# Bidirectional Mamba block with FFN on 8 cores: large loads issued one at a time, FFN weights in ten pieces, C's rows stored in load order

## The chip, the cores and the metric

The kernel runs as one program on all 8 cores of a Trainium2 chip, four cores on each of two dies. Each core has TensorE (PE), VectorE (DVE), ScalarE (ACT), GpSimd (POOL) and SyncE (SP), which here only issues DMAs. The metric is the device time in microseconds (us) of the slowest core.

## What is computed

The input is 16 sequences of 256 tokens with 128 channels, in float32. Two residual steps follow each other: a normalised bidirectional Mamba block (two directions of 256 inner channels, 16 states each), and a normalised gated FFN of width 512 with two hidden layers. In short, per sequence:

```python
def mamba(x, ...):                       # once forward, once on the flipped sequence
    xi, z = split(x @ in_w.T)
    u = silu(conv1d(xi, conv_w) + conv_b)
    dt, B, C = split(u @ xproj_w.T)      # 8, 16 and 16 columns
    delta = softplus(dt @ dt_w.T + dt_b)
    h[t] = exp(delta[t] * A) * h[t-1] + delta[t] * B[t] * u[t]      # for each channel and state
    y[t] = (h[t] * C[t]).sum(states) + u[t] * Dp
    return (y * silu(z)) @ out_w.T
x = x + layernorm(block(layernorm(x)))   # block: both directions, joined, projected, normalised
h = silu(lin(xn, w1)) * lin(xn, w2)      # xn = layernorm(x)
h = gelu(lin(h, h1)); h = gelu(lin(h, h2))
x = x + layernorm(lin(h, w3))
```

## The kernel before

Each core takes two sequences, s = 0 and 1, and has its own copy of the weights in DRAM. For each engine a list of step names (ORDER) sets the order of its instructions; engines meet by semaphores only. A step such as f1:bt1 belongs to stream f1 (the front part of sequence 1), b0 to b2 are the back parts with the FFN.

The recurrence is cut into tiles of (sequence, group q of 128 inner channels, stretch of tokens), and each tile into NR = 4 units u of 32 channels x 4 values of j on the 128 partitions, with the 4 states k beside each other in the free dimension. For a unit, ScalarE makes `decay` (L661, exp of delta times A), TensorE makes `dbu` (L960), VectorE runs the `scan` (L895), and GpSimd multiplies with C (`prod`, L521). After four units TensorE adds up the states (`sums`, L973 and L979) and VectorE applies the gate (`gate`, L826). Units 0 to 15 are sequence 0, of 256 tokens; units 16 to 23 are the first half of sequence 1, direction 0, of 128 tokens, and before each of their products GpSimd keeps the last state (L519). A unit's scan needs its decay and its dbu; TensorE has two dbu buffers, so a dbu waits for the scan two units earlier.

Delta and C lie by channel or state on partitions, and a unit needs them repeated. So SyncE takes them through DRAM. `dstore` (L409) stores delta in four DMAs, and `rep` n (L421) loads tile n's delta rows four times, each DMA 128 KB onto 32 partitions (pieces of 4 KB), into one of NREP = 2 buffers; it waits for the store and for the decays that free the buffer. `c` (L393) stores the 16 rows of C of a sequence and direction in one DMA, `cl` (L400) loads them in four of 128 KB, each with rows of 1 KB repeated over 32 partitions. rep4 is for units 16 to 19, rep5 for units 20 to 23, cl01 (sequence 0, direction 1) for the products from unit 8, cl10 for those from unit 16.

The FFN weights are loaded by SyncE too: h2 (1 MB) behind c00, w1 and w2 (256 KB each) behind affine, h1 (1 MB) behind rep4. Affine is three loads of one row of 512 B, each repeated over 128 partitions. SyncE issues all its DMAs in the order of its list and waits only where a step needs data or a free buffer, so loads without such a wait go out at once, behind whatever is in flight. TensorE waits for all FFN weights at the first step of b0:a.

Of the kernel before, what the change touches and what calls it, by code (L numbers as in the profile page):

```python
# [17 lines left out]
ALL_SEQS, L, C = 16, 256, 128  # L18
SEQS = ALL_SEQS // CORES
DI, NS, RANK, TAPS = 256, 16, 8, 4  # L20
# [4 lines left out]
NJ, DW = 4, 32  # L25
NK = NS // NJ
NR = 128 // DW
HL = L // 2
HT = HID // 128
# [9 lines left out]
NREP = 2  # L39
# [10 lines left out]
def steps(text):  # L50
    return text.split()
# [65 lines left out]
    "sp": steps("c00 ffn_h2 cl00 dstore01 rep1 dstore02 c01 rep2 cl01 affine ffn_in rep3 c10 dstore10 rep4 ffn_h1 c11 "  # L117
                 "rep5 cl10 dstore12 cl11 rep6 rep7 rep8 rep9 out0 out1 out2"),
}
PE_ORDER = ORDER["pe"]  # L120
WARM = 5
# [101 lines left out]
def build(nc, x, w, out):  # L223
    f32 = mybir.dt.float32
    ALU, ACT, AX = mybir.AluOpType, mybir.ActivationFunctionType, mybir.AxisListType

    c_dram = nc.dram_tensor("c_rows", (SEQS, 2, NS, L), f32).ap()
    delta_dram = nc.dram_tensor("delta_rows", (SEQS, NQ, DW, NR, L), f32).ap()
    x_seq = x.rearrange("s (h p) c -> s p h c", p=128)
    out_seq = out.rearrange("s (h p) c -> s p h c", p=128)  # L230
# [1 line left out]
    with ExitStack() as ctx:  # L232
        def sb(name, shape, dtype=f32):
            return ctx.enter_context(nc.sbuf_tensor(name, shape, dtype))

        def sem(name):
            return ctx.enter_context(nc.semaphore(name))
# [14 lines left out]
        XD = sb("x_dbl", [128, SEQS, 2, L])  # L252
# [26 lines left out]
        w1T, w2T = sb("w1_t", [128, HID]), sb("w2_t", [128, HID])  # L279
        h1T, h2T = sb("h1_t", [128, HT, HID]), sb("h2_t", [128, HT, HID])  # L280
# [71 lines left out]
        w_front, w_comb, w_w3, w_affine, w_ffn = (sem(n) for n in ("w_front", "w_comb", "w_w3", "w_affine", "w_ffn"))  # L352
# [9 lines left out]
        rep_in = [sem(f"rep_in{i}") for i in range(NREP)]  # L362
        delta_out = [{g[0]: sem(f"delta_out{s}_{g[0]}") for g in GROUPS[s]} for s in range(SEQS)]
        c_out = [[sem(f"c_out{s}_{d}") for d in range(2)] for s in range(SEQS)]
        c_in = [[sem(f"c_in{s}_{d}") for d in range(2)] for s in range(SEQS)]
# [20 lines left out]
        @block.sync  # L386
        def _(sp):
            def load(dst, src, s_):
                sp.dma_start(dst, src).then_inc(s_, 16)

            def c_store(s, d):
                done(sp, "act", f"f{s}:xd{d}")
                sp.dma_start(c_dram[s, d], XD[RANK + NS:RANK + 2 * NS, s, d, :]).then_inc(c_out[s][d], 16)  # L393

            def c_load(s, d):

                sp.wait_ge(c_out[s][d], 16)
                for j in range(NJ):
                    rows = c_dram[s, d].rearrange("(m j) l -> j m l", j=NJ)[j:j + 1]
                    sp.dma_start(CR[DW * j:DW * (j + 1), s, d, :, :],  # L400
                                 rows.to_broadcast([DW, NK, L])).then_inc(c_in[s][d], 16)

            def delta_store(s, g):

                group = [t for t in GROUPS[s] if t[0] == g][0]
                q = slice(g, group[-1] + 1)
                done(sp, "dve" if s == 0 and g < DT else "pool", f"f{s}:mark{g}")
                for r in range(NR):
                    sp.dma_start(delta_dram[s, q, :, r].rearrange("q p l -> p q l"),  # L409
                                 DEL[DW * r:DW * (r + 1), s, q, :]).then_inc(delta_out[s][g], 16)  # L410

            def rep_load(n):

                s, q, _, _ = TILES[n]
                group = [g for g in GROUPS[s] if q in g][0]
                sp.wait_ge(delta_out[s][group[0]], 16 * NR)
                if n >= NREP:

                    sp.wait_ge(dA_ready, (n - NREP + 1) * NR)
                for j in range(NJ):  # L420
                    sp.dma_start(REP[DW * j:DW * (j + 1), n % NREP, :, :],  # L421
                                 delta_dram[s, q]) \
                        .then_inc(rep_in[n % NREP], 16)

            load(XT[:, 0, :, :], x_seq[0], x_in[0])
            load(n_in[:, 0, :], w["in_t"][:, 0, 0:DI], w_in[0])
            load(tap_rows[:, :], w["taps"].rearrange("a d (k c) -> (a d k) c", k=TAPS), w_taps)
            load(cols[:, :], w["columns"], w_cols)
            sp.wait_ge(padded, 2)
            load(xpT[:, :, 0:RANK + 2 * NS], w["xproj_t"], w_front)  # L430
            load(dtT[0:RANK, :, :], w["dt_t"], w_front)
            load(AR[:, :, :], w["a_log"], w_alog)
            load(n_in[:, 1, :], w["in_t"][:, 1, 0:DI], w_in[1])
            load(XT[:, 1, :, :], x_seq[1], x_in[1])
            load(zT[:, :, :].rearrange("p (d t) c -> p d (t c)", d=2), w["in_t"][:, :, DI:2 * DI], w_z)
            load(n_out, w["out_w"], w_comb)
            load(PT, w["proj_t"], w_comb)
            load(w3row[:, :], w["w3_s"].to_broadcast([128, C]), w_w3)
            load(w3T[:, :, :], w["w3_t"], w_w3)
            def out_store(b):  # L440
                s, ts = BACKS[b]
                done(sp, "dve", f"b{b}:res_d")
                t = slice(ts[0], ts[-1] + 1)
                sp.dma_start(out_seq[s][:, t, :], X1[:, s, t, :]).then_inc(out_done, 16)

            def take(step):
                if step == "affine":
                    load(lnw[:, :], w["ln_w"].to_broadcast([128, C]), w_affine)
                    load(lnb[:, :], w["ln_b"].to_broadcast([128, C]), w_affine)
                    load(pb[:, :], w["proj_b"].to_broadcast([128, C]), w_affine)  # L450
                elif step == "ffn_in":
                    load(w1T[:, :], w["w1_t"], w_ffn)
                    load(w2T[:, :], w["w2_t"], w_ffn)
                elif step == "ffn_h1":
                    load(h1T[:, :, :], w["h1_t"], w_ffn)
                elif step == "ffn_h2":
                    load(h2T[:, :, :], w["h2_t"], w_ffn)
                elif step[:3] == "rep":
                    rep_load(int(step[3:]))
                elif step[:3] == "out":  # L460
                    out_store(int(step[3:]))
                else:
                    {"c": c_store, "cl": c_load, "dstore": delta_store}[step[:-2]](int(step[-2]), int(step[-1]))

            for step in ORDER["sp"]:
                take(step)
            sp.wait_ge(out_done, 16 * len(BACKS))
# [441 lines left out]
        def _(pe):  # L909
# [73 lines left out]
            def take(step):  # L983
# [7 lines left out]
                if step == "taps":  # L991
# [3 lines left out]
                    for t in range(DT):  # L995
                        n = 2 * TAPS
# [12 lines left out]
                s = int(st[1])  # L1009
                n = int(name[-1]) if name[-1].isdigit() else None  # L1010
# [51 lines left out]
                elif kind == "in":  # L1062
                    d, t = n // DT, n % DT
# [21 lines left out]
                    pe.wait_ge(gated, (NQ, len(TILES) - 2, len(TILES))[s])  # L1085
                    i_ = combine(s, [1], False, True) if s == 2 else combine(s, range(NQ), True, True)
                elif kind in ("a", "b"):
                    pe.wait_ge(w_ffn, 64)
                    done(pe, "act", f"{st}:xT")
                    if s == 2:  # L1090

# [82 lines left out]
```

## Time and profile before

| | before |
|---|---|
| median of 3 runs | 181.46 us (181.34 to 183.14) |
| the profiled execution's own time | 182.04 us |
| its span on the slowest core (5) | 180.3 us |
| spans of the 8 cores | 172.8 to 180.3 us |
| busy on core 5: PE, DVE, ACT, POOL | 147.0, 135.8, 127.4, 89.9 us |
| data queue q1 | 9408 packets, 12.55 MB, 27.0% of 16 engines' span |
| instruction queue q8 | 27 packets, 0.44 MB |

A busy share is the time in which an engine had an instruction running, over the span of that core. "issue" as the reason of an idle time means that the profile shows nothing that the engine waited for. The span runs from the first to the last instruction of a core; the own time of the execution is 1.8 us longer.

### The profile page before, as it was taken

The page shows a single profiled execution, that of the slowest core. Times are in us where ns is not written, and L with a number is a line of the kernel's source. Part 1 is how long each engine was busy: PE and PEld are TensorE (multiplying, and loading weights), DVE is VectorE, ACT ScalarE, POOL GpSimd, SP SyncE. Part 2 cuts the span into 40 slices and gives each one's busy share as a digit, 9 for nine tenths or more (in the row PEclk, how much of TensorE's full clock was granted, in tenths as well). Part 3 has the DMA queues.
Part 4 walks back from the last instruction along what each step waited for, and adds up shares of the span by engine and source line. Part 5 has one row for each costly group of instructions (what it writes and reads, how often), then busy time and mean ns, then how long its engine had stood idle before and what let it go on. Part 6 is the DMA issues. An engine that isn't in the chain of part 4 may idle for free.

```text
span 180.3 us, 7871 instructions; the slowest of 8 cores (172.8 to 180.3 us)
## 1 busy us (share of the span) xinstructions
PE 147.0 (82%) x3404; PEld 116.5 (65%) x3404; DVE 135.8 (75%) x233; ACT 127.4 (71%) x297; POOL 89.9 (50%) x80
## 2 busy tenths in 40 slices
PE   7984499879950899765399796889999999999990
PEld 7863377646640776534348564646678789999990
DVE  2799989999993499995248999999989882602134
ACT  3337766999999378956407999989976578087560
POOL 6000206339599078895470779879926820210002
PEclk9999969999997599999759999999999999999999
DMA  3663911502445400289551333003000000000001
GB/s 70 122 176 105 214 42 35 119 5 62 140 114 173 96 7 4 58 208 293 127 148 45 93 105 109 20 4 120 4 2 4 4 0 0 4 0 2 4 0 58
DMA packets 9443, 13.05 MB, mean 72 GB/s; under 512 B 2288, under 2 KB 7480, under 8 KB 9152
## 3 DMA queue, kind: packets, MB, share of 16 engines
q1 hardware_dynamic: 9408, 12.55, 27.0%
q8 instruction: 27, 0.44, 1.0%
q14 instruction: 8, 0.07, 0.2%
HBM read 11.29 MB, written 1.25 MB: 70 GB/s over the span
## 4 chain that ended last, share of the span: by engine, by line
PE 40%; DVE 13%; issue 8%; ACT 3%; DVEq 0%; ACTq 0%
PE bank L1101 12%; DVE prod L895 8%; PE dbu L960 7%; PE y L979 5%; PE bank L1094 3%; PE dbu L1101 3%; ACT decays L661 3%; PE y L973 2%; PE bank L1060 2%; PE bank L1107 1%; DVE b_on_diagonals L807 1%; DVE normed L712 1%; PE y L1101 1%; PE bank L933 1%; PE dbu L1094 1%
## 5 line engine op out<-in xcount | busy, mean ns | idle before, releaser
L521 POOL TENSOR_TENSOR prod<-prod,c_rep 128x1024 f32<-128x1024 f32 (+1 forms) x38 | 74.6, 1980 | 19.9 <-DVE prod L895 18.6
L895 DVE TENSOR_TENSOR_SCAN prod<-decays,dbu 128x1024 f32<-128x1024 f32 (+1 forms) x32 | 63.3, 2006 | 12.0 <-PE dbu L960 9.8
L661 ACT ACTIVATE decays<-delta_rep,a_rep 128x256 f32<-128x256 f32 (+1 forms) x144 | 53.2, 449 | 5.9 <-DMA delta_rep<-delta_rows 3.6
L960 PE MATMUL dbu<-b_on_diagonals,du_t 64*32 64x128 f32 x2048 | 41.5, 291 | 11.0 <-issue 5.8
L960 PEld LDWEIGHTS dbu<-b_on_diagonals,du_t 64*32 64x32 f32 x2048 | 31.6, 112 | 20.5 <-issue 10.9
L476 POOL TENSOR_TENSOR rstd<-var_eps,minus_half 128x1 f32<-128x1 f32 (+1 forms) x9 | 5.2, 580 | 50.4 <-DVE var_eps L705 50.4
L548 ACT ACT_TABLE_LOAD x20 | 25.7, 1283 | 1.1 <-PEq L1163 0.7
L1101 PE MATMUL bank<-ffn_of_sequence,h_t 128*128 128x128 f32 (+1 forms) x128 | 22.5, 329 | 0.0
L1101 PEld LDWEIGHTS bank<-ffn_of_sequence,h_t 128*128 128x128 f32 x128 | 19.1, 191 | 2.2 <-issue 0.6
L979 PE MATMUL y<-prod,fold 128*32 128x256 f32 (+1 forms) x320 | 17.4, 359 | 2.5 <-issue 1.7
L979 PEld LDWEIGHTS y<-prod,fold 128*32 128x32 f32 x320 | 10.1, 117 | 8.5 <-issue 3.8
L625 ACT ACTIVATE du_t<-bank 128x512 f32<-128x512 f32 x8 | 4.7, 588 | 12.9 <-PE bank L1060 12.9
L888 DVE TENSOR_TENSOR_SCAN prod<-decays,state_between_stretches,dbu 128x128 f32<-128x128 f32 x32 | 12.5, 455 | 0.4 <-ACT decays L661 0.4
L794 DVE SCALAR_TENSOR_TENSOR u<-bank,tap_columns,u 128x255 f32<-128x255 f32 (+2 forms) x24 | 11.6, 482 | 0.9
L691 DVE BATCH_NORM_STATS2 stats<-bank 128x6 f32<-128x128 f32 x15 | 4.0, 290 | 9.4 <-PE bank L1107 8.1
L1060 PE MATMUL bank<-ident,du 128*32 128x128 f32 x256 | 9.0, 285 | 2.2 <-DVE du L773 2.0
L1060 PEld LDWEIGHTS bank<-ident,du 128*32 128x32 f32 x256 | 7.1, 115 | 4.4 <-DVE du L773 2.1
L807 DVE TENSOR_TENSOR b_on_diagonals<-two_small_idents,bank 128x2048 f32<-128x2048 f32 x4 | 9.1, 2268 | 0.0
L647 ACT ACTIVATE ffn_of_sequence<-bank,columns 128x256 f32<-128x256 f32 (+1 forms) x8 | 2.8, 419 | 8.3 <-PE bank L1101 8.3
L485 POOL TENSOR_TENSOR du<-delta,u 128x512 f32<-128x512 f32 x3 | 3.8, 1272 | 9.3 <-DVE delta L770 9.3
L1050 PE MATMUL bank<-xproj_t,u 128*32 128x8 f32 x256 | 3.2, 179 | 5.3 <-issue 4.5
L661 ACT ACTIVATE decays<-bank,a_rep 128x256 f32<-128x256 f32 x16 | 6.1, 489 | 2.0 <-PE bank L1040 2.0
(116 smaller groups left out, 207.4 us busy)
## 6 DMA issues: line engine op xcount, KB each, us to landing
delta_rep<-delta_rows SPq DMA_DIRECT2D x36, 128.0 KB, 3.0
h_t<-in_h_t_dram SPq DMA_DIRECT2D x2, 1024.0 KB, 8.4
c_rep<-c_rows SPq DMA_DIRECT2D x16, 128.0 KB, 5.2
w_t<-in_w_t_dram SPq DMA_DIRECT2D x3, 256.0 KB, 8.1
delta_rows<-delta SPq DMA_DIRECT2D x12, 64.0 KB, 2.1
x_tok<-in_x_dram SPq DMA_DIRECT2D x2, 128.0 KB, 3.0
in_t<-in_in_t_dram SPq DMA_DIRECT2D x2, 128.0 KB, 2.7
z_t<-in_in_t_dram SPq DMA_DIRECT2D x1, 256.0 KB, 6.7
```

Of the source, the lines that this page charges most:

```text
L521: nc.gpsimd.tensor_tensor(state(u), state(u), CR[:, s, d, :, l:l + n], ALU.mult).then_inc(pool_prod_ready, 1)
L548: nc.scalar.add_instruction(mybir.InstLoadActFuncSet(act_func_set_id=TABLES[of], name=nc.get_next_instruction_name(), engine=nc.scalar.eng ...
L661: i_ = act_fn(decays(u)[:, n * k:n * (k + 1)], delta_, ACT.Exp, scale=AR[:, NR * q + r, k:k + 1])
L794: i_ = nc.vector.scalar_tensor_tensor(u_[:, to], x_[:, of], tap_cols[:, t, d, k:k + 1], u_[:, to], ALU.mult, ALU.add)
L807: nc.vector.tensor_tensor(DG[:, n, :, :, :].rearrange("p g m t -> p (g m) t"), eyes[:, :].rearrange("p (a t) -> p a t", a=1).to_broadcast(by),
L888: i_ = nc.vector.tensor_tensor_scan(state(u)[:, k, :], decays(u)[:, t], dbu(u)[:, t], HS[:, NR * q + r, k:k + 1], ALU.mult, ALU.add)
L895: nc.vector.tensor_tensor_scan(h_, a_, b_, 0.0, ALU.mult, ALU.add).then_inc(scan_done, 1)
L960: i_ = mm(o, DUT[rows, q, g, DW * r:DW * (r + 1)], DG[rows, d, g, j:NS // 2:NJ, :], start=True, stop=True)
L979: i_ = mm(Y[DW * r:DW * (r + 1), 0, 0:n], fold[:, :], part(PR[:, i % 2, r, :, :], n)[:, k, :], start=False, stop=(k == NK - 1))
L1060: i_ = mm(o[DW * i:DW * (i + 1), 128 * g:128 * (g + 1)], DU[:, n, GT * g + DW * i % GT:][:, 0:DW], ident[:, :], start=True, stop=True)
L1094: i_ = mm(o, {"a": w1T, "b": w2T}[kind][:, 128 * n:128 * (n + 1)], X2T[:, BACKS[int(step[1])][0], columns(step)], start=True, stop=True)
L1101: i_ = mm(o, w_[:, k, 128 * n:128 * (n + 1)], src[:, k, columns(step)], start=(k == 0), stop=(k == HT - 1))
```

## The change

SyncE gets a rule: each `rep`, each `cl` and each piece of the FFN weights waits until the one of these before it has landed (one_at_a_time). The DMAs of one step go out together. Affine, the stores and the loads at the start are not under the rule. The FFN weights become ten pieces of 256 KB: ffn0 and ffn1 are w1 and w2, ffn2 to ffn5 the four slices of h1, ffn6 to ffn9 those of h2. C's rows lie in DRAM in the order in which a load reads them, so a load reads pieces of 4 KB; for that, each store of C becomes four DMAs of four rows.

```diff
-    "sp": steps("c00 ffn_h2 cl00 dstore01 rep1 dstore02 c01 rep2 cl01 affine ffn_in rep3 c10 dstore10 rep4 ffn_h1 c11 "
-                 "rep5 cl10 dstore12 cl11 rep6 rep7 rep8 rep9 out0 out1 out2"),
+    "sp": steps("c00 cl00 ffn0 ffn1 ffn2 dstore01 rep1 ffn3 dstore02 c01 rep2 cl01 affine rep3 c10 ffn4 ffn5 ffn6 ffn7 "
+                 "ffn8 ffn9 dstore10 rep4 c11 rep5 cl10 dstore12 cl11 rep6 rep7 rep8 rep9 out0 out1 out2"),
...
-    c_dram = nc.dram_tensor("c_rows", (SEQS, 2, NS, L), f32).ap()
+    c_dram = nc.dram_tensor("c_rows", (SEQS, 2, NJ, NK, L), f32).ap()
...
             def c_store(s, d):
                 done(sp, "act", f"f{s}:xd{d}")
-                sp.dma_start(c_dram[s, d], XD[RANK + NS:RANK + 2 * NS, s, d, :]).then_inc(c_out[s][d], 16)
+                for m in range(NK):
+                    sp.dma_start(c_dram[s, d, :, m], XD[RANK + NS + NJ * m:RANK + NS + NJ * (m + 1), s, d, :]) \
+                        .then_inc(c_out[s][d], 16)
 
             def c_load(s, d):
 
-                sp.wait_ge(c_out[s][d], 16)
+                sp.wait_ge(c_out[s][d], 16 * NK)
+                one_at_a_time(c_in[s][d], 16 * NJ)
                 for j in range(NJ):
-                    rows = c_dram[s, d].rearrange("(m j) l -> j m l", j=NJ)[j:j + 1]
+                    rows = c_dram[s, d, j:j + 1]
...
                     sp.wait_ge(dA_ready, (n - NREP + 1) * NR)
+                one_at_a_time(rep_in[n % NREP], 16 * NJ * ((n + 1) // NREP))
                 for j in range(NJ):
...
+            in_flight = []
+
+            def one_at_a_time(landed, count):
+
+                if in_flight:
+                    sp.wait_ge(*in_flight.pop())
+                in_flight.append((landed, count))
+
+            def ffn_load(i):
+
+                one_at_a_time(w_ffn, 16 * (i + 1))
+                if i < 2:
+                    load((w1T, w2T)[i][:, :], w[("w1_t", "w2_t")[i]], w_ffn)
+                else:
+                    k = (i - 2) % HT
+                    load((h1T, h2T)[(i - 2) // HT][:, k, :], w[("h1_t", "h2_t")[(i - 2) // HT]][:, k, :], w_ffn)
...
-                elif step == "ffn_in":
-                    load(w1T[:, :], w["w1_t"], w_ffn)
-                    load(w2T[:, :], w["w2_t"], w_ffn)
-                elif step == "ffn_h1":
-                    load(h1T[:, :, :], w["h1_t"], w_ffn)
-                elif step == "ffn_h2":
-                    load(h2T[:, :, :], w["h2_t"], w_ffn)
+                elif step[:3] == "ffn":
+                    ffn_load(int(step[3:]))
...
-                    pe.wait_ge(w_ffn, 64)
+                    pe.wait_ge(w_ffn, 16 * (2 + 2 * HT))
```

On SyncE's list, the first place is that of rep2, cl01 and affine, ahead of the end of sequence 0's loads. Before, it reads (delta_rep loads are rep steps, c_rep loads are cl steps, w_t is w1 and w2, lnw, lnb and proj_b_rows are affine):

```order
L393 DMA c_rows<-x_dbl 16x256
L421 DMA delta_rep<-delta_rows 32x1024 x4
L400 DMA c_rep<-c_rows 32x4x256 x4
L389 DMA lnw<-in_ln_w_dram 128x128
L389 DMA lnb<-in_ln_b_dram 128x128
L389 DMA proj_b_rows<-in_proj_b_dram 128x128
L389 DMA w_t<-in_w_t_dram 128x512 x2
L421 DMA delta_rep<-delta_rows 32x1024 x4
```

Now the same place reads (h_t is a piece of h1 or h2):

```order
L394 DMA c_rows<-x_dbl 4x256 x4
L425 DMA delta_rep<-delta_rows 32x1024 x4
L403 DMA c_rep<-c_rows 32x1024 x4
L389 DMA lnw<-in_ln_w_dram 128x128
L389 DMA lnb<-in_ln_b_dram 128x128
L389 DMA proj_b_rows<-in_proj_b_dram 128x128
L425 DMA delta_rep<-delta_rows 32x1024 x4
L394 DMA c_rows<-x_dbl 4x256 x4
L389 DMA h_t<-in_h_t_dram 128x512 x6
```

w1 and w2 have left their place between affine and rep3, and six pieces stand behind c10. The second place is what follows there, dstore10 to cl10. Before, on SyncE:

```order
L409 DMA delta_rows<-delta 32x2x256 x4
L421 DMA delta_rep<-delta_rows 32x1024 x4
L389 DMA h_t<-in_h_t_dram 128x2048
L393 DMA c_rows<-x_dbl 16x256
L421 DMA delta_rep<-delta_rows 32x1024 x4
L400 DMA c_rep<-c_rows 32x4x256 x4
```

And now:

```order
L412 DMA delta_rows<-delta 32x2x256 x4
L425 DMA delta_rep<-delta_rows 32x1024 x4
L394 DMA c_rows<-x_dbl 4x256 x4
L425 DMA delta_rep<-delta_rows 32x1024 x4
L403 DMA c_rep<-c_rows 32x1024 x4
```

The 1 MB load of h1 has left the place behind rep4; dstore10, whose rows are the first of both, now has six weight pieces ahead of it on SyncE. The lists of the other engines are as before.

## Rows read from the trace of the kernel before

**Rows 1.** The list of cores: span, mean granted clock.

```profile
core 0: 172.8 us, clock 0.969
...
core 5: 180.3 us, clock 0.951
```

**Rows 2.** Core 5, TensorE: timeline (start, us, instructions, idle before), one window.

```profile
59.44 3.23 PE L960 MATMUL dbu<-b_on_diagonals,du_t 64*32 64x128 f32 x108 [5.25 <-issue]
...
88.41 0.33 PE L1050 MATMUL bank<-xproj_t,u 128*32 128x8 f32 x10 [4.52 <-issue]
...
91.40:94.60 3.20, 3.20 (x40) 0.55 0.63 182
```

**Rows 3.** Core 5, VectorE: timeline.

```profile
61.10 2.29 DVE L895 TENSOR_TENSOR_SCAN prod<-decays,dbu 128x1024 f32<-128x1024 f32 x1 [5.42 <-PE dbu L960]
...
89.95 2.33 DVE L895 TENSOR_TENSOR_SCAN prod<-decays,dbu 128x512 f32<-128x512 f32 x2 [3.31 <-PE dbu L960]
...
102.60 1.21 DVE L895 TENSOR_TENSOR_SCAN prod<-decays,dbu 128x512 f32<-128x512 f32 x1
```

**Rows 4.** Core 5, DMA view of 46.5 to 56.5, then of 56.5 to 58 us.

```profile
q1 hardware_dynamic: 928, 0.86, 30.6%
issues: line engine op xcount, KB each, median us to landing
...
proj_b_rows<-in_proj_b_dram SPq DMA_DIRECT2D x1, 64.0 KB, 9.7
...
q8 instruction: 1, 0.02, 3.8%
```

**Rows 5.** Core 5, DMA view of 79.5 to 85, then of 85 to 87 us.

```profile
q1 hardware_dynamic: 389, 1.59, 100.9%
...
q8 instruction: 1, 0.02, 4.0%
```

**Rows 6.** Core 5, SyncE: timeline of its DMA issues.

```profile
16.18 1.90 SPq L400 DMA_DIRECT2D c_rep<-c_rows  x4
...
31.83 1.70 SPq L421 DMA_DIRECT2D delta_rep<-delta_rows  x4
40.24 2.56 SPq L409 DMA_DIRECT2D delta_rows<-delta  x4
42.84 0.44 SPq L393 DMA_DIRECT2D c_rows<-x_dbl  x1
...
71.40 2.48 SPq L409 DMA_DIRECT2D delta_rows<-delta  x4
75.22 1.71 SPq L421 DMA_DIRECT2D delta_rep<-delta_rows  x4
```

**Rows 7.** Core 5, DMA view: landings of issues at 0.7, at 13.8 and from 97.5.

```profile
x_tok<-in_x_dram SPq DMA_DIRECT2D x1, 128.0 KB, 2.4
...
h_t<-in_h_t_dram SPq DMA_DIRECT2D x1, 1024.0 KB, 7.5
...
delta_rep<-delta_rows SPq DMA_DIRECT2D x4, 128.0 KB, 2.7
```

**Rows 8.** Core 5, ScalarE: timeline at decay16.

```profile
82.58 1.28 ACT L661 ACTIVATE decays<-delta_rep,a_rep 128x128 f32<-128x128 f32 x4 [3.62 <-DMA delta_rep<-delta_rows]
```

**Rows 9.** Core 5, GpSimd: timeline, products 16 and 19.

```profile
89.33 0.19 POOL L519 COPY state_between_stretches<-prod 128x4 f32<-128x4 f32 x1 [1.18 <-DMA c_rep<-c_rows]
89.60 1.27 POOL L521 TENSOR_TENSOR prod<-prod,c_rep 128x512 f32<-128x512 f32 x1
...
99.04 1.28 POOL L521 TENSOR_TENSOR prod<-prod,c_rep 128x512 f32<-128x512 f32 x1
```

**Rows 10.** Core 0, TensorE: timeline at the second pause.

```profile
81.02 0.33 PE L1050 MATMUL bank<-xproj_t,u 128*32 128x8 f32 x10 [3.83 <-issue]
```

**Rows 11.** SyncE: timeline at dstore02, core 0, then core 1.

```profile
39.60 2.54 SPq L409 DMA_DIRECT2D delta_rows<-delta  x4
...
41.59 2.26 SPq L409 DMA_DIRECT2D delta_rows<-delta  x4
```

## Prediction

> **What bounds the kernel now.** I read the list of cores first, then the timelines of TensorE and VectorE, then the DMA view over short windows, and last SyncE's timeline. The cores differ by 7.5 us although all run the same program on equal shares [rows 1], so something random costs the slow ones time. The chain of waits on the page begins with "issue" and names no culprit, so I looked for TensorE's own pauses. On core 5, the slowest, TensorE stops twice with nothing that it waits for: 5.25 us before 59.44, in the middle of a group of dbu matmuls, and 4.52 us before 88.41, in the middle of the f1:bt1 matmuls [rows 2]. VectorE pays for both, 5.42 us at 61.10 and 3.31 us at 89.95 [rows 3]. Behind the second pause TensorE ran its sums (91.4 to 94.6) at a granted clock of 0.55, so mostly at the lower level, 1.2 GHz [rows 2].
>
> What ends the pauses is in the DMA view. Queue q8 loads instructions, 16 KB at a time. From 46.5 to 56.5 us it moved nothing, while thirteen loads were issued on q1 (cl01, affine, w1 and w2, rep3); one q8 packet ran between 56.5 and 58, and TensorE went on at 59.44 [rows 4]. From 79.5 to 85 again nothing on q8 beside 1.59 MB on q1 (the 1 MB h1 load, rep5, cl10); one packet between 85 and 87, and TensorE went on at 88.41 [rows 5]. So I read the pauses as TensorE out of instructions, with its fetch standing behind data loads that were already queued. The fastest core has the second pause too, 3.83 us [rows 10].
>
> The second thing to see is what SyncE's loads are waited for. decay16 waited 3.62 us for rep4, and product 16 on GpSimd 1.18 us for cl10 [rows 8, 9]. These two are the only loads of the middle part with no slack.
>
> **The change, part by part.** Four times c_store becomes four DMAs: 3 more at 0.44 us of SyncE each [rows 6], 1.3 us a time. For c00, c10 and c11 they are hidden (c10 and c11 lie in the flights of rep3 and rep4); c01 stands ahead of rep2. c_load keeps its four DMAs and bytes, in 4 KB pieces as the delta_rep loads have them; the trace has no such c load, and I price it as a rep load. The 2 MB of h weights leave the places behind c00 and rep4, w1 and w2 leave the place behind affine. That takes the backlog away in which both fetches stood: at either place at most 512 KB are in flight now, so a fetch should wait 0 to 2 us, not 5 or 6.
>
> What the change adds is a chain on SyncE: each large load waits until the one before has landed, and everything behind it on SyncE waits too. A group of four takes 1.3 us to its last issue and 2.7 us more to land, 4.0 us [rows 6, 7]. A single 256 KB piece is not in the trace. Bounds: 2.4 us (128 KB alone) and 4.0 us (512 KB as a group); the 1 MB load landed in 7.5 us, which gives 3.1 us by a straight line between 128 KB and 1 MB [rows 7]. I take 2.8 us, under the line since part of the 7.5 us was behind a store.
>
> On core 5: c01 starts at 42.84 as before [rows 6] and takes 1.8, so rep2 starts at 44.6 and lands at 48.6, cl01 at 52.6, rep3 at 56.6. The three affine broadcasts go out unguarded just ahead of rep3; they were slow before, the last landed after 9.7 us [rows 4], 5.7 more than a group. I give rep3 1.4 us for them (bounds 0 and 5.7), since w1 and w2 are no longer beside them: 58.0. Six pieces follow ahead of dstore10. The sixth is issued at 58.0 + 5 x 2.8 = 72.0, so dstore10 starts at 72.4. It was 71.40 before, when it waited for its data; without the first pause the data would be ready some 5 us earlier, so here SyncE itself becomes what is late. dstore10 to rep4 took 3.8 us [rows 6]: rep4 starts at 76.2 and lands at 80.2 (decay16 started at 82.58 [rows 8]). rep5 and cl10 are chained behind it: cl10 lands at 88.2, against 89.3 before. Then GpSimd does products 16 to 19, 1.5 us each [rows 9], to 94.1. Before, product 19 ended at 100.3, because scan19 was late behind the second pause; now scan19 is done by about 92 and the queue of products is the later. From the end of product 19 to scan22 it was 2.3 us [rows 3, 9] (sums4, dbu22), so scan22 starts at 96.4 instead of 102.60, 6.2 us earlier, and behind that nothing changes. Core 5 would have 180.3 - 6.2 = 174.1.
>
> The cores lose less to chance then, and the slowest is the one that starts late: core 1 is at dstore02 1.35 us later than core 5 (41.59 against 40.24) [rows 6, 11]. So the slowest core has 175.4. The profiled execution's own time is 182.04, 1.8 above its span: 177.2. (Its time lies 0.6 above the median of 181.46; I leave that, as the slowest core is no longer the same one.)
>
> What hides the other pieces: ffn0 to ffn2 run between cl00 (16.18) and rep1 (31.83); cl00's group and three pieces take 4.0 + 8.4 us of those 15.7. ffn3 runs between rep1 and dstore02, where SyncE had 6.7 us idle (33.53 to 40.24) for a landing of 2.7 and a piece [rows 6]. If that cover went, each piece would cost its 2.8 us.
>
> DMA: Bandwidth & Descriptors (the Trainium skill), section Bandwidth, speaks against the change: it wants 1 MiB or more in a DMA, because each pays about 2 us whatever its size. By its formula a 256 KB piece would be 2.6 us, an estimate, and the sum 176.2. The rows agree in kind: 2.4 us for 128 KB against 7.5 for eight times as much.
>
> **Rivals.** *All of the gain comes.* Pieces take 2.4 us (-2.0) and affine costs rep3 nothing (-1.4); VectorE's own work then bounds. Core 0, with a second pause of 3.83 us, has 172.8 [rows 1, 10]; less 3 us of it, plus 2.0 us for core 1, which comes to dstore02 that much later [rows 11], plus 1.8 gives 173.6. Time 173.6 to 176. For it: a load in a quiet stretch lands in 2.4 to 2.7 us [rows 7]. Against it: twelve loads stand in a row from rep2 to cl10, and each has to be quick.
>
> *The pauses stay.* The fetch may be late for a reason other than the queue, or the unguarded affine loads may do it: q8 stood still while they were the bulk of what was in flight. Then VectorE still loses most of 5.4 + 3.3 us, and cl10 is no earlier: 180 to 183, no change that can be told. A rule points there: by the section on queues, rings and completion order of the same page of the Trainium skill, an engine goes round between the queue rows packet by packet, so that a fetch never stands behind a row's whole backlog. The windows of rows 4 and 5 speak against it.
>
> *Slower: the six pieces hold up dstore10.* With all eight cores loading at once a piece may take as long as the group, 4.0 us and more. Each 0.1 us adds 0.5 us to rep4, decay16 and cl10; at 4.0 us a piece the sum is 183.2, 1% over before, and beyond it slower. A long affine delay (5.7 us) would do two thirds of the same alone. For it: in the full queue of before the last affine row took 9.7 us [rows 4]. Against it: full queues are what the change ends.
>
> **How the numbers follow.** A difference under about 1% can't be told from none here. Forecast (one-at-a-time chain gives part back, 176 to 179.6) 0.43, all of the gain 0.19, pauses stay 0.24, slower 0.14. So faster by over 1% is 0.62, within 1% 0.24, slower 0.14. The range from 173.0 to 183.0 leaves out the slower case and a little of the case of the full gain.
>
> **What would show it.** Right: no TensorE pause on "issue" over 2.5 us on any core; SyncE's waits led by h_t landings between 58 and 72, dstore10 issued within 1 us of the last piece and later than its data; GpSimd waiting for c_rep near 88; spans of the cores within 3 us. Wrong: a pause left near 55 to 60 (then affine is the cause); pieces over 3.5 us; POOL not waiting for c_rep, which would mean that VectorE bounds the stretch and the time is nearer to 174.

## The result, and the profile after

| | after |
|---|---|
| median of 4 runs | 189.29 us (186.96 to 190.08) |
| before, on the same chip | 181.59 us; ratio 1.033, 95% interval 1.026 to 1.041 |
| the profiled execution's own time | 186.96 us |
| its span on the slowest core (1) | 185.2 us; the 8 cores 181.6 to 185.2 us |
| busy on core 1: PE, DVE, ACT, POOL | 149.4, 136.3, 127.4, 90.0 us |
| data queue q1 | 8736 packets, 12.55 MB, 24.7% |
| instruction queue q8 | 27 packets, 0.44 MB |

The change makes the kernel 3.3% slower; 177.2 us was forecast, and the range ended at 183.0. The engines do the same work as before. The profiled execution was the quickest of the four: its own time is 4.9 us above that of the profile before (182.04), where the medians are 7.7 us apart, so the rows below account for 4.9 us, and no trace shows the rest. Some executions of every kernel here run longer, with a lower granted clock on one die; the ratios leave them out, except that of g3 below, whose four executions were all of that kind, and f1, f3, e3 and g3 were profiled in such an execution, so their rows serve for the order of the waits. The cores did come closer together (3.6 us apart, 7.5 before [rows 1]), but at the slow end:

```profile
core 1: 185.2 us, clock 0.933
...
core 5: 185.1 us, clock 0.926
core 6: 181.6 us, clock 0.953
```

I follow core 5, as the prediction did. Its SyncE, in the timeline of DMA issues (start, us, instructions), answers to [rows 6]:

```profile
42.08 1.47 SPq L394 DMA_DIRECT2D c_rows<-x_dbl  x4
43.66 1.69 SPq L425 DMA_DIRECT2D delta_rep<-delta_rows  x4
48.60 2.46 SPq L403 DMA_DIRECT2D c_rep<-c_rows  x4
...
53.43 1.72 SPq L425 DMA_DIRECT2D delta_rep<-delta_rows  x4
...
62.02 16.82 SPq L389 DMA_DIRECT2D h_t<-in_h_t_dram  x6
78.89 3.83 SPq L412 DMA_DIRECT2D delta_rows<-delta  x4
85.47 1.70 SPq L425 DMA_DIRECT2D delta_rep<-delta_rows  x4
...
93.83 1.69 SPq L403 DMA_DIRECT2D c_rep<-c_rows  x4
```

rep2 and cl01 go out as worked out. From rep3 on each row is later than forecast: the first piece at 62.02 (58.0), dstore10 at 78.89 (72.4), rep4 at 85.47 (76.2). The view of waits sums up SyncE's part on this core (engine, line, waited for: us in total, times, longest):

```profile
SPq L389 <- DMA h_t<-in_h_t_dram: 14.7, 5, 3.4
...
SPq L389 <- DMA delta_rep<-delta_rows: 7.5, 2, 5.4
```

Five waits of 3 us for pieces, and one of 5.4 us for rep3. The timelines of ScalarE (decay16, [rows 8]), GpSimd (product 16, [rows 9]), VectorE (scan16 and scan22, [rows 3]) and TensorE ([rows 2]) show who waits for that:

```profile
89.56 1.28 ACT L677 ACTIVATE decays<-delta_rep,a_rep 128x128 f32<-128x128 f32 x4 [12.34 <-DMA delta_rep<-delta_rows]
```

```profile
99.34 0.19 POOL L535 COPY state_between_stretches<-prod 128x4 f32<-128x4 f32 x1 [4.21 <-DMA c_rep<-c_rows]
```

```profile
90.87 1.22 DVE L911 TENSOR_TENSOR_SCAN prod<-decays,dbu 128x512 f32<-128x512 f32 x1 [10.59 <-ACT decays L677]
...
107.30 1.22 DVE L911 TENSOR_TENSOR_SCAN prod<-decays,dbu 128x512 f32<-128x512 f32 x1 [2.16 <-PE dbu L976]
```

```profile
59.77 1.07 PE L1076 MATMUL bank<-ident,du 128*32 128x128 f32 x12 [2.97 <-issue]
...
82.02 0.27 PE L1066 MATMUL bank<-xproj_t,u 128*32 128x8 f32 x10 [1.46 <-issue]
...
92.14 1.11 PE L976 MATMUL dbu<-b_on_diagonals,du_t 64*32 64x128 f32 x32 [9.27 <-DVE prod L911]
```

Read from the bottom up: TensorE's second pause is down to 1.46 us from 4.52 [rows 2], as the change wants it, and nothing comes of it. From 82.87 us, right behind it, TensorE stands still for 9.27 us behind a scan that stands behind decay16, and decay16 stands 12.34 us behind rep4. The first pause is still there, 2.97 us (3.29 on core 1). The page's chain (of core 1), which began with "issue" before, now has the loads in second place:

```profile
PE 37%; DMA 26%; DVE 16%; SPq 9%; issue 7%; POOL 4%; DVEq 0%
```

scan22 starts 4.7 us later than before (107.30 against 102.60 [rows 3]) and the span of core 5 is 4.8 us longer: nearly all that core 5 loses in this profile, it loses ahead of scan22.

### The profile page after: what moved, and what is told of

The parts are those of the page before. It is cut to its first block, busy times and chain, and to the rows that moved or that the text cites. A ratio compares the mean times of both kernels' runs of the same rounds, so it can differ in the third digit from the quotient of the medians.

```text
span 185.2 us, 7893 instructions; the slowest of 8 cores (181.6 to 185.2 us)
## 1 busy us (share of the span) xinstructions
PE 149.4 (81%) x3404; PEld 117.4 (63%) x3404; DVE 136.3 (74%) x233; ACT 127.4 (69%) x297; POOL 90.0 (49%) x80
## 2 busy tenths in 40 slices
DMA packets 8771, 13.05 MB, mean 70 GB/s; under 512 B 2384, under 2 KB 5528, under 8 KB 8736
## 3 DMA queue, kind: packets, MB, share of 16 engines
q1 hardware_dynamic: 8736, 12.55, 24.7%
## 4 chain that ended last, share of the span: by engine, by line
PE 37%; DMA 26%; DVE 16%; SPq 9%; issue 7%; POOL 4%; DVEq 0%
PE bank L1117 12%; DMA h_t<-in_h_t_dram 9%; DMA delta_rep<-delta_rows 7%; DVE prod L911 6%; PE dbu L976 6%; DMA c_rep<-c_rows 5%; PE bank L1110 3%; PE dbu L1117 3%; POOL prod L537 3%; SPq L425 2%; PE y L995 2%; DMA in_t<-in_in_t_dram 2%; SPq L412 2%; DVE u L810 2%; SPq L389 2%
## 5 line engine op out<-in xcount | busy, mean ns | idle before, releaser
L911 DVE TENSOR_TENSOR_SCAN prod<-decays,dbu 128x1024 f32<-128x1024 f32 (+1 forms) x32 | 63.3, 2008 | 16.9 <-ACT decays L677 9.7
L976 PE MATMUL dbu<-b_on_diagonals,du_t 64*32 64x128 f32 x2048 | 39.9, 285 | 14.3 <-DVE prod L911 13.2
L976 PEld LDWEIGHTS dbu<-b_on_diagonals,du_t 64*32 64x32 f32 x2048 | 30.4, 110 | 23.7 <-DVE prod L911 17.0
L995 PE MATMUL y<-prod,fold 128*32 128x256 f32 (+1 forms) x320 | 18.5, 378 | 1.9 <-POOL prod L537 1.9
L1076 PE MATMUL bank<-ident,du 128*32 128x128 f32 x256 | 10.6, 306 | 5.5 <-issue 3.3
L1076 PEld LDWEIGHTS bank<-ident,du 128*32 128x32 f32 x256 | 8.1, 123 | 8.0 <-issue 4.9
L501 POOL TENSOR_TENSOR du<-delta,u 128x512 f32<-128x512 f32 x3 | 3.8, 1273 | 18.5 <-DVE delta L786 18.5
L989 PE MATMUL y<-u,d_diag 128*32 128x256 f32 (+1 forms) x80 | 6.4, 396 | 1.5 <-DVE silu_z L842 1.4
```

The source lines that it names most:

```text
L911: nc.vector.tensor_tensor_scan(h_, a_, b_, 0.0, ALU.mult, ALU.add).then_inc(scan_done, 1)
L976: i_ = mm(o, DUT[rows, q, g, DW * r:DW * (r + 1)], DG[rows, d, g, j:NS // 2:NJ, :], start=True, stop=True)
L989: mm(Y[c, 0, 0:n], DD[:, q, c], U[:, s, q, l:l + n], start=True, stop=False)
L995: i_ = mm(Y[DW * r:DW * (r + 1), 0, 0:n], fold[:, :], part(PR[:, i % 2, r, :, :], n)[:, k, :], start=False, stop=(k == NK - 1))
L1076: i_ = mm(o[DW * i:DW * (i + 1), 128 * g:128 * (g + 1)], DU[:, n, GT * g + DW * i % GT:][:, 0:DW], ident[:, :], start=True, stop=True)
```

## The experiments

The theory to test: SyncE's chain of waits sets the end, through dstore10, rep4 and cl10 (A). Its rivals: the C part costs something; the data rate, not the waiting, makes the pieces long; the pauses matter more than the chain. All kernels ran 3 rounds beside the kernel before. This table holds for every run what core 5's timelines show (starts in us) and the median, with the ratio to before and its interval. Each letter is a set that ran together. The kernel before had a median of 183.0 us beside the e set, 183.25 beside f and 183.61 beside g, so kernels of different sets are compared by their ratios. The rows are one core of one execution, and the median is that of the slowest core: core 5 of e1 has a span of 169.9 us, where its core 6 has 179.5.

| | dstore10 | decay16 | product 16 | scan22 | span, core 5 | median, ratio |
|---|---|---|---|---|---|---|
| before | 71.40 | 82.58 | 89.33 | 102.60 | 180.3 | 181.46 |
| after | 78.89 | 89.56 | 99.34 | 107.30 | 185.1 | 189.29, 1.033 (1.026 to 1.041) |
| e1 C part alone | 66.02 | 76.41 | 83.33 | 92.59 | 169.9 | 181.1, 0.989 (0.982 to 0.996) |
| e2 six pieces unguarded | 68.22 | 82.14 | 89.66 | 97.92 | 177.4 | 180.18, 0.986 (0.981 to 0.991) |
| e3 six pieces late | 66.54 | 75.16 | 84.51 | 93.69 | 184.8 | 192.96, 1.049 (1.038 to 1.060) |
| e4 before, weights early | 73.16 | 82.54 | 88.86 | 99.88 | 178.5 | 182.4, 0.994 (0.989 to 0.999) |
| f1 affine early | 78.83 | 89.92 | 99.58 | 108.28 | 186.0 | 191.15, 1.053 (1.037 to 1.068) |
| f2 three pieces for six | 69.24 | 79.84 | 89.40 | 97.28 | 175.1 | 181.97, 1.004 (0.996 to 1.012) |
| f3 spread, affine early | 68.38 | 77.72 | 87.48 | 95.59 | 173.8 | 178.45, 0.982 (0.976 to 0.988) |
| f4 before, affine early | 66.22 | 75.22 | 83.22 | 94.31 | 173.0 | 183.99, 1.014 (0.998 to 1.029) |
| g1 spread, affine first | 66.92 | 75.64 | 84.65 | 92.55 | 171.3 | 176.38, 0.960 (0.952 to 0.967) |
| g2 no waits | 68.91 | 80.16 | 86.78 | 95.31 | 173.8 | 180.23, 0.979 (0.970 to 0.989) |
| g3 spread, one at a time | 66.96 | 75.94 | 92.78 | 101.93 | 181.8 | 187.85, 1.022 (1.013 to 1.030) |
| g4 before, affine first | 67.48 | 77.30 | 85.65 | 97.01 | 175.1 | 180.56, 0.981 (0.975 to 0.987) |

In every row but e3's the span less scan22 is 77.3 to 79.9 us. So for core 5 the question is when scan22 starts.

**e1, the C part alone**, in the kernel before:

```diff
-                sp.dma_start(c_dram[s, d], XD[RANK + NS:RANK + 2 * NS, s, d, :]).then_inc(c_out[s][d], 16)
+                for m in range(NK):
+                    sp.dma_start(c_dram[s, d, :, m], XD[RANK + NS + NJ * m:RANK + NS + NJ * (m + 1), s, d, :]) \
+                        .then_inc(c_out[s][d], 16)
```

> The kernel before with the part on C alone: the DRAM layout in load order and four stores of C instead of one. Loads of the FFN weights as before, no one-at-a-time rule. Theory A (the loss comes from SyncE's chain of waits: six pieces and a slow rep3 stand ahead of dstore10, which decay16 and product 16 hang on): this part adds 1.3 us of SyncE ahead of rep2 and nothing else on the path, so 181 to 183 us, within 1% of before. Theory B (stores of C in four, or repeated 4 KB reads of one row, are themselves slow, so that cl01 and what is behind it lands late): 184 us or more.

181.1 us, 1.1% under before. Whatever the three more DMAs per store cost, the layout with them is no slower as a whole; this half of the change is not the cause.

**e2, the six middle pieces without a wait**, else as after:

```diff
-                one_at_a_time(w_ffn, 16 * (i + 1))
+                if i < 4:
+                    one_at_a_time(w_ffn, 16 * (i + 1))
```

> The changed kernel, but the six pieces ffn4 to ffn9 go out at once behind c10, with no wait before them and none by rep4 on them. All else as changed. Theory A (SyncE held up by waits): dstore10 starts when its data are there, near 68 to 71 us instead of 78 to 81, and the time falls to 178 to 182 us. Theory C (the data rate is what delays dstore10 and rep4, whoever waits): the six pieces still take until about 80 us to land, rep4 lands no earlier than 86, and the time stays at 186 or more. TensorE's pause near 58 to 62 should grow by some us in both, as 1.5 MB stand ahead of its fetch.

SyncE on core 1, and TensorE's pauses on core 5:

```profile
56.85 3.74 SPq L389 DMA_DIRECT2D h_t<-in_h_t_dram  x6
66.03 2.02 SPq L412 DMA_DIRECT2D delta_rows<-delta  x4
70.88 1.70 SPq L425 DMA_DIRECT2D delta_rep<-delta_rows  x4
```

```profile
60.70 1.07 PE L1077 MATMUL bank<-ident,du 128*32 128x128 f32 x12 [2.53 <-issue]
68.52 0.63 PE L1067 MATMUL bank<-xproj_t,u 128*32 128x8 f32 x53 [2.44 <-issue]
72.63 1.07 PE L977 MATMUL dbu<-b_on_diagonals,du_t 64*32 64x128 f32 x54 [2.23 <-issue]
```

With the waits of the six pieces taken out 9.1 us of the time come back by the medians (4.7% by the ratios), and the kernel is 1.4% faster than before. The time is in the range that A gave, 178 to 182 us. This is the run that shows A. The pieces in bulk bring pauses back (2.44 and 2.23 us here; the longest are on other cores, 4.60 us on core 0, 4.86 on core 3 and 5.69 on core 2), which the waits had prevented, at a far higher price:

```profile
67.18 0.93 PE L1067 MATMUL bank<-xproj_t,u 128*32 128x8 f32 x53 [5.69 <-issue]
```

**e3, the six pieces behind rep6 to rep8**, one at a time:

```diff
-... rep3 c10 ffn4 ffn5 ffn6 ffn7 ffn8 ffn9 dstore10 rep4 c11 rep5 cl10 dstore12 cl11 rep6 rep7 rep8 rep9
+... rep3 c10 dstore10 rep4 c11 rep5 cl10 dstore12 cl11 rep6 ffn4 rep7 ffn5 ffn6 rep8 ffn7 ffn8 ffn9 rep9
```

> The changed kernel with the six pieces ffn4 to ffn9 moved behind cl11, between rep6 and rep9, where SyncE waits for decays anyway. One at a time as changed. Theory A: dstore10 near 68 to 71 us, rep4 4 to 5 us later, decay16 near 78 to 80, second pause of TensorE 1 to 2 us; 175 to 179 us. The first pause (near 58 to 62) stays, as affine is where it was. Theory B or C: 184 us or more.

The middle is 13.6 us earlier than after (scan22 at 93.69), as A said. But the forecast of the time, 175 to 179 us, failed by 14 us, since all of it is lost again, as TensorE on core 1 shows at the first step of b0:a:

```profile
133.20 3.45 PE L1110 MATMUL bank<-x_t,w_t 128*128 128x256 f32 x8 [14.36 <-DMA h_t<-in_h_t_dram]
```

TensorE wanted the weights at 118.8 us (133.20 - 14.36); on the other cores it waited 9.1 to 13.2 us for them. In this order and one at a time the pieces come too late. f3 and g1 below put four of the six behind rep6 and rep7 without waits.

**e4, before with all four weight loads behind cl00, without waits.**

```diff
-... c00 ffn_h2 cl00 dstore01 ... affine ffn_in rep3 c10 dstore10 rep4 ffn_h1 c11 ...
+... c00 cl00 ffn_h2 ffn_in ffn_h1 dstore01 ... affine rep3 c10 dstore10 rep4 c11 ...
```

> The kernel before, with its own four loads of FFN weights (2.5 MB) moved to the place behind cl00, all at once and without waits; C as before. The middle part then has no weight load at all. If the fetches of TensorE stood behind the weight loads, both pauses of before shrink: the second to 1 to 2 us, the first to what affine alone makes, 2 to 3 us; 175 to 178 us. If the fetch is late for another reason, the pauses stay and the time is 180 to 182. The rival price: rep1 or an early fetch stands behind 2.5 MB between 18 and 29 us, which would show as a pause of up to 3 us there.

TensorE on core 1:

```profile
29.41 0.67 PE L960 MATMUL dbu<-b_on_diagonals,du_t 64*32 64x128 f32 x13 [2.86 <-issue]
59.06 2.38 PE L960 MATMUL dbu<-b_on_diagonals,du_t 64*32 64x128 f32 x84 [2.82 <-issue]
...
88.12 0.26 PE L1050 MATMUL bank<-xproj_t,u 128*32 128x8 f32 x10 [2.17 <-issue]
```

The pause moved with the bulk: 4.24 us near 87 on this core before, 2.17 now, and a new one at 29.41. The pause near 59 stays although w1 and w2 have left its place; what is still there is affine. The time is within 1% of before: the second pause shrank as forecast for a fetch that stands behind the weight loads, to 2.60 us at most on all cores, but the 175 to 178 us that went with it did not come.

**f1, after with affine behind cl00**, and **f4, the same move in the kernel before:**

```diff
-... c00 cl00 ffn0 ffn1 ... rep2 cl01 affine rep3 ...
+... c00 cl00 affine ffn0 ffn1 ... rep2 cl01 rep3 ...
```

> The changed kernel with the affine parameters loaded behind cl00 (where no group or piece waits behind them) instead of behind cl01. Everything else of SyncE's chain is as in the changed kernel. Theory A (the waits of SyncE's chain set the end, and rep3 is slow because the affine load's repeated rows lie beside it): rep3 to ffn4 takes about 4.2 us instead of 5.6 to 8.6, all that is behind it on SyncE (the pieces, dstore10, rep4, cl10) moves up by 1.5 to 4 us, and the pause of TensorE near 60 to 62 us, 2.1 to 3.4 us in the changed kernel, is under 1 us; time 185 to 187 against 189.3. Theory B (rep3 is slow for another reason, its place beside c_rep group 1 for one): rep3 still takes 5.5 us or more, and the time is 188 to 190.

> The kernel before with only the affine parameters moved behind cl00. It tells what makes TensorE's first pause (3 to 5 us near 59 us in the kernel before). Theory A (affine's rows, moved slowly, hold the instruction fetch): the pause falls to under 1.5 us and the time by 1 to 3 us, to 178 to 180. Theory D (the 1 MB FFN load or rep3 beside it holds the fetch): the pause stays above 2.5 us and the time at 181 to 183.

TensorE of f1 on core 1, then of f4 on core 1; neither has a pause on "issue" above 1.1 us between 50 and 66 us:

```profile
30.99 0.67 PE L976 MATMUL dbu<-b_on_diagonals,du_t 64*32 64x128 f32 x13 [3.09 <-issue]
```

```profile
30.63 0.67 PE L960 MATMUL dbu<-b_on_diagonals,du_t 64*32 64x128 f32 x13 [4.03 <-issue]
```

The landings of affine in f4, core 1 (DMA view from 18.5 to 29 us: KB each, us to landing):

```profile
lnw<-in_ln_w_dram SPq DMA_DIRECT2D x1, 64.0 KB, 8.1
lnb<-in_ln_b_dram SPq DMA_DIRECT2D x1, 64.0 KB, 8.2
proj_b_rows<-in_proj_b_dram SPq DMA_DIRECT2D x1, 64.0 KB, 9.0
```

The pause follows affine from 59 to 31 us, in both kernels. Not on every core: on core 5 of f4, where the rows landed in 5.1 to 5.7 us, there is none at either place, and cores 2, 4 and 6 of f4 keep one of 2.25 to 2.70 us between 55 and 60 us, where w1, w2 and rep3 still go out together. Both forecasts of the time failed, for a reason that the first one has in it: the waiting is only moved. In f1 the loads of w1 and w2 now stand behind the slow rows (9.0 us for the two issues on core 1, 3.1 in after), rep3 starts 3.2 us later on core 5, and what rep3 then saves (61.43 - 56.60 = 4.8 us to the first piece, 8.6 in after) is used up.

**f2, three pieces of 512 KB for six of 256 KB**, each waited for:

```diff
-... c10 ffn4 ffn5 ffn6 ffn7 ffn8 ffn9 dstore10 ...
+... c10 ffn4 ffn5 ffn6 dstore10 ...
```

> The changed kernel with its six middle FFN pieces as three of 512 KB, each still awaited by SyncE: the same bytes with three waits instead of six. Theory A (each wait costs a fixed part, about 2.3 us of a 3.3 us piece): the stretch from the first piece to dstore10 goes from 16.8 to 17.8 us down to 12.5 to 13.5, dstore10 and all behind it come 4 to 5 us earlier, and the time is 184 to 186. Theory C (the pieces take long because the queue moves the bytes at that rate): the stretch stays at 16.5 us or more and the time at 188 to 190.

```profile
61.68 7.52 SPq L389 DMA_DIRECT2D h_t<-in_h_t_dram  x3
69.24 1.86 SPq L412 DMA_DIRECT2D delta_rows<-delta  x4
74.70 3.04 SPq L425 DMA_DIRECT2D delta_rep<-delta_rows  x4
```

The same 1.5 MB are issued over 7.5 us instead of 16.8 on core 5. Two waits of 3.8 us stand where five of 3.4 us stood: twice the bytes cost 0.4 us more (1.3 on core 1, where it is 9.78 / 2 against 17.79 / 5). Worked out so for each of the eight cores, 2.0 to 3.0 us of a 256 KB piece are fixed. The time fell by 7.3 us by the medians (2.9% by the ratios); I had expected 4, and counted three intervals where there are two. The data rate as the cause is out.

**g3, every wait kept, the six pieces spread one by one between the groups:**

```diff
-... c10 ffn4 ffn5 ffn6 ffn7 ffn8 ffn9 dstore10 rep4 c11 rep5 cl10 dstore12 cl11 rep6 rep7 rep8 rep9 ...
+... c10 ffn4 dstore10 rep4 ffn5 c11 rep5 ffn6 cl10 ffn7 dstore12 cl11 rep6 ffn8 rep7 ffn9 rep8 rep9 ...
```

> The changed kernel, every wait kept, with the six middle pieces spread one by one between the groups (behind c10, rep4, rep5, cl10, rep6 and rep7) and the affine where it was. Theory A (what costs is that SyncE stands still six times in a row ahead of dstore10): dstore10 is issued within 5 us of c10 or when its data is ready, near 70 us, rep4 near 76, each further group 3 us later than without pieces; time 180 to 183. Rival: one at a time is too slow wherever the pieces stand, since groups and pieces together fill SyncE; then waits move to rep6 to rep8 and the time is 185 or more.

ScalarE on core 5, at the first decay for rep6:

```profile
105.92 6.52 ACT L677 ACTIVATE decays<-delta_rep,a_rep 128x256 f32<-128x256 f32 x16 [14.95 <-DMA delta_rep<-delta_rows]
```

The rival was right. dstore10 and decay16 are early (66.96, 75.94), but a group and a piece one after the other take 8.4 us, and the waits turn up at cl10 (10.32 us) and rep6 (14.95 us). One at a time was too slow in all three places tried (after, e3, g3). The ratio here (1.013 to 1.030) can't be told from that of after (1.026 to 1.041).

**g2, after with no wait between loads at all** (one_at_a_time returns at once).

> The changed kernel with none of SyncE's waits between loads: order, pieces and C layout stay. If the waits for groups are free or useful (the case for one load at a time), this is no faster than the version whose six middle pieces alone are free of waits: 180 us or more. If the waits cost on groups too, the time is 176 to 179. The first pause of TensorE (affine) stays in both.

180.23 us, as e2 within the spread. The waits that e2 kept, those of the groups and of ffn0 to ffn3, cost and bring nothing that can be told here.

**f3 and g1, versions built from this:** pieces unguarded and spread (two behind c10, one behind rep6, three behind rep7); affine behind cl00 in f3, as SyncE's first step, at 8 us, in g1. **g4 is the kernel before with affine first.**

```diff
-... "c00 cl00 affine ffn0 ffn1 ffn2 dstore01 rep1 ffn3 dstore02 c01 rep2 cl01 rep3 c10 ffn4 ffn5 dstore10 rep4 ..."
+... "affine c00 cl00 ffn0 ffn1 ffn2 dstore01 rep1 ffn3 dstore02 c01 rep2 cl01 rep3 c10 ffn4 ffn5 dstore10 rep4 ..."
```

> An order made from theory A: the affine load behind cl00, FFN pieces 4 to 9 issued without waits and spread, two behind c10, one behind rep6, three behind rep7, so that no group waits for more than two of them. Theory A: dstore10 within 3 us of c10, decay16 and product 16 wait for no DMA, no pause of TensorE above 3 us, and the time is 174 to 178, below the version whose six pieces are merely unguarded (180.2). Against it: if the spread pieces delay rep7 or rep8, scans of the last tiles wait for delta_rep and the time is 180 or more.

> The version with the affine parameters early and the pieces spread, but with the affine load as SyncE's first step behind the setup, at 8 us, where SyncE waits until 14 us for its first step and no instruction fetch that TensorE needs falls beside it. The run with the affine behind cl00 showed that the pause goes with the load: near 60 us it was gone and a pause of 1.2 to 4.0 us stood near 30 us. Theory E (wherever the three repeated-row loads lie, the fetch and the load waited for behind them are held): here neither pause, dstore01 and rep1 as early as in the changed kernel, and 174 to 177 us. Against it: the affine rows hold up the first store of C, all behind it comes 2 to 4 us later, and the time is 178 or more.

> The kernel before with only the affine parameters moved, to SyncE's first step behind the setup. Theory E: TensorE's pause of 1.4 to 5.3 us near 59 us falls to under 1 us with none in its place near 30 us, and the time by 1 to 4 us, to 178 to 181. Rival (the wait of SyncE for x_dbl at 14 us is not free: the rows still move when the first store of C does): no gain, 182 or more.

f3 has 178.45 us, just outside the 174 to 178 forecast, and two of its signs failed: on core 5 decay16 still waited 1.28 us for rep4 and product 16 waited 3.76 us for cl10, and core 6 has a pause of 4.22 us near 30 us, where affine now is.

g1 on core 5: affine among SyncE's first issues, TensorE's only pause on "issue" above 1 us between 22 and 100 us, and decay16:

```profile
8.09 0.43 SPq L389 DMA_DIRECT2D lnw<-in_ln_w_dram  x1
...
9.03 1.17 SPq L389 DMA_DIRECT2D proj_b_rows<-in_proj_b_dram  x1
14.18 1.38 SPq L394 DMA_DIRECT2D c_rows<-x_dbl  x4
```

```profile
66.33 1.07 PE L977 MATMUL dbu<-b_on_diagonals,du_t 64*32 64x128 f32 x54 [1.03 <-issue]
```

```profile
75.64 1.28 ACT L678 ACTIVATE decays<-delta_rep,a_rep 128x128 f32<-128x128 f32 x4 [0.31 <-DMA delta_rep<-delta_rows]
```

g1 has 176.38 us, 4.0% under the kernel before and the best of all, within its forecast. Both pauses are gone, with none over 1.5 us on any core between 22 and 100 us, and decay16 waits 0.31 us (product 16 still waits 2.40 us): this is what the prediction took the change to be. g4 shows how much one moved step gives by itself, 1.9%, in the range forecast, but not in the way: its pause near 59 us was to fall under 1 us, and it is 3.29 us on core 1, where w1, w2 and rep3 still go out in bulk, and 1.56 on core 5. Its second pause stays (3.97 us on core 5).

## Why the prediction was wrong, by its steps

**What bounds the kernel before: right in part.** The two pauses do cost: g1 without them, and with C's new layout (0.4 to 1.8% by itself, e1), is 4.0% faster. That each stood behind data loads holds for the second, which went from 4.52 to 1.46 us on core 5 when the 1 MB load left. The first was put down to the backlog as a whole, "so a fetch should wait 0 to 2 us", with "at most 512 KB" in flight; but affine's 192 KB are under no rule and lie on top of a group. On cores 1 and 5 the pause is still 3.29 and 2.97 us, with w1 and w2 gone; f1 and f4 showed that it goes where affine goes. The backlog is not out of it: in g4, with affine away and the bulk left, core 1 kept 3.29 us. Either is enough, and only f1, f3 and g1, with neither, have no pause there. The prediction named affine as a thing to watch, and gave the pause that it makes no price in the sum.

[rows 4, 5] already held a difference that I passed over: the 16 DMA engines were busy 30.6% of the stretch ahead of the first pause and 100.9% ahead of the second. From 52.5 to 56.5 us, with w1, w2, two of affine's rows and the first loads of rep3 issued and not yet landed, core 5 of the kernel before moved hardly anything (DMA view: packets, MB, share of 16 engines; 22 GB/s):

```profile
q1 hardware_dynamic: 175, 0.09, 7.2%
```

So on this core the loads and TensorE did not wait there for engines that were busy moving bytes. In the kernel after, core 1 has 30 GB/s at 16.7% from 54 to 59 us. What held both is not shown.

**The chain on SyncE, the step that failed: the right mechanism, mis-sized in four terms.** On core 5:

| term | predicted | measured | error |
|---|---|---|---|
| rep3 and affine, to the first piece | 58.0 | 62.02 | +4.0 |
| first piece to dstore10, five waits | 14.4 | 16.9 | +2.5 |
| dstore10 to rep4 | 3.8 | 6.6 | +2.8 |
| rep4 to product 16 | 12.0 | 13.9 | +1.9 |
| product 16 to scan22 | 8.2 | 8.0 | -0.2 |
| sum at scan22 | 96.4 | 107.3 | +10.9 |

The span of core 5 missed by the same, 185.1 against 174.1. *rep3*: I gave affine's rows 1.4 us of bounds 0 and 5.7; it was 5.4 (62.02 against 56.6), near the upper end; 0.8 of it lies ahead of rep3, which went out 4.8 us behind cl01 instead of 4.0. Only the row of 9.7 us bore on it, and I argued it down with w1 and w2; the rows are slow without those too (5.6 to 8.2 us on core 5 in the kernel after). *Pieces*: 3.3 to 3.4 us against 2.8; the straight line gave 3.1, and f2 shows that the fixed part is most of it. *dstore10 to rep4*: 3.8 us came from a row with nothing in flight ahead of the store. Now the sixth piece is, since nothing waits for it before dstore10: the store's four issues took 3.83 us instead of 2.48. But that is part of it only. Core 5 happened to be the quickest of the eight in the profile before (3.8 to 5.0 us, median 4.7) and the slowest in the one after (4.9 to 6.6, median 5.7). So about 1 us of the 2.8 goes with the piece, as in f1 (5.5 to 6.2 us), and the rest is chance between cores, which I had not allowed for. *rep4 to product 16*: rep4 and rep5 took 4.1 and 4.3 us, but from cl10's first issue to product 16 it was 5.5 us instead of 4.0; dstore12 went out beside it, and whether it is the reason was not tried.

**The rival "slower".** This is what happened, by its own mechanism and at its own place: the six pieces hold up dstore10, and a long affine delay "would do two thirds of the same alone". I had it decide from 4.0 us a piece, with all else as forecast. At 3.3 us a piece it was reached all the same, because three more terms of the same chain missed in the same direction; I summed terms that were each priced in a quiet stretch, though all lie in one chain of loads, beside stores, pieces and rows. 0.14 for this case was too low.

**Rival "pauses stay".** Its first half came true for the first pause. Its price did not matter: the pause of 3 us is in the kernel after, ahead of a wait of 12.

The rule beside it (the Trainium skill, DMA: Bandwidth & Descriptors, on queues, rings and completion order: a DMA engine takes turns between queues packet by packet) is not settled by e2: six pieces, 1.57 MB, went out within 3.7 us on core 5, which at the rate of [rows 5] (1.59 MB in 5.5 us) is a backlog of 5.4 us. TensorE's pauses beside it were 2.4 and 2.2 us there, well under the backlog as the rule has it, but 4.60 us on core 0 and 5.69 on core 2, as long as all of it.

**The signs.** "No pause over 2.5 us" failed (2.97 on core 5, 3.29 on core 1, 3.41 on core 4); dstore10 right behind the last piece and later than its data came true; GpSimd waits for c_rep, 11 us later than forecast; the spans are 3.6 us apart, not within 3. Against the term that hid the early pieces nothing speaks: rep2 and cl01 started at 43.66 and 48.60, as forecast (44.6, 48.6).

**The size of a load.** The Trainium skill (the same page, section Bandwidth) asks for 1 MiB or more in a DMA. The 2 us that each pays are a fit for DMAs issued from GpSimd (section Anatomy of one DMA). For a load that an engine waits for, f2 agrees, though SyncE issued it: 2.0 to 3.0 us fixed. For loads that nobody waits for one by one, e2 and g1 show that 256 KB pieces need not cost time: both are faster than the kernel before (1.4 and 4.0%).

## What to carry to other kernels

A wait per load on a queue's engine turns each landing's fixed 2 to 3 us into time of the chain; count every wait between the data and its user, and what else is in flight beside each, before calling it free. Break a backlog by spreading small loads without waits. And look for the few slow loads, here three rows of 512 B repeated over 128 partitions: put them where nothing waits behind them and no pause can follow, which gave 1.9% by itself and 4.0% with the spread pieces and C's new layout.

## What the runs showed of the hardware

- A 64 KB load of one 512 B row repeated over 128 partitions landed in 2.7 to 9.7 us over all cores of the kernels before and after (medians 5.4 and 5.7) and in 2.7 to 9.5 us elsewhere, a `rep` load of 128 KB in a median of 2.7 to 3.2. Whether the repeated address or the size of the packets makes it slow wasn't tried.
- 192 KB of such loads go with a pause of TensorE of 3 to 4 us on some cores (3.0 to 3.3 us on three cores of f1, 3.2 to 4.0 on three of f4). With 1.5 MB of pieces issued at once the longest pause of a core was 2.5 to 5.7 us (e2). The size of what is in flight does not tell how long TensorE pauses. That a pause is an instruction fetch held up is read from the q8 packets beside it [rows 4, 5]; no run tested it.
- On core 5 of the kernel before, the DMA engines stood nearly idle for 4 us (7.2% of their time) while w1, w2, two of affine's rows and the first loads of rep3 were issued and had not landed.
